# Running the tail of a 16-head attention and its expert layer half by half over the 256 tokens

## The diff under test

The list of pieces now has the stages from `soft_add` to the third norm's transpose twice, once for each half, with pieces of the two halves interleaved. Each half has a PSUM bank of its own for its transposes, output product and gate logits. The softmax sums are taken by GpSimd half by half, the FIRST half's ahead of its share of the LAST half's products. VectorE's first reduction of its own products (`dot_sum` 0) stands ahead of the FIRST half's maxima. Four experts instead of three go to ScalarE, four instead of five to VectorE; the experts are multiplied for the whole FIRST half before the LAST, and then weighed, added and normed half by half. The rms statistics and the gate's softmax are still done once for both halves. Several products on the zero tile are dropped or wait for other signals.

```diff
...
 BY_POOL = 1
-BY_ACT = (2, 3, 4)
+BY_ACT, BY_DVE = (2, 3, 4, 7), (0, 1, 5, 6)
...
           ("project_out", LAST)]
 FEED = ([("qkv", FIRST), ("turn_x", LAST), ("dot", 2), ("qkv", LAST), ("residual1", 0), ("dot_sum", 2), ("dot", 3), ("dot_sum", 3), ("dot", 0), ("dot", 1),
-         ("soft", FIRST), ("dot_sum", 0), ("dot_sum", 1), ("soft", LAST),
-         ("mix", 2), ("mix_sum", 2), ("mix", 3), ("mix_sum", 3), ("mix", 0), ("mix", 1), ("soft_add", 0), ("mix_sum", 0), ("mix_sum", 1), ("soft_rec", 0),
-         ("mix_scale", 0)]
-        + once("turn_mix", "out1", "root2", "turn2", "gate", "gate_norm") + counted("experts", NP))
-SECOND = (once("norm3", "scale3", "turn3", "qkv3") + counted("taylor", H1 // 2)
+         ("dot_sum", 0), ("soft", FIRST), ("soft_add", FIRST), ("dot_sum", 1), ("soft", LAST),
+         ("mix", 2), ("mix_sum", 2), ("mix", 3), ("mix_sum", 3), ("mix", 0), ("mix", 1), ("soft_add", LAST), ("mix_sum", 0), ("soft_rec", 0),
+         ("mix_scale", FIRST), ("turn_mix", FIRST), ("mix_sum", 1), ("out1", FIRST), ("mix_scale", LAST), ("keep_y", FIRST), ("turn_mix", LAST),
+         ("turn2", FIRST), ("out1", LAST), ("keep_y", LAST), ("root2", 0), ("gate", FIRST), ("expert_pair", 0), ("turn2", LAST), ("expert_pair", 1),
+         ("gate", LAST), ("choose", 0)] + [("expert_pair", p) for p in range(2, NE)] + [("weigh_experts", FIRST), ("norm3", FIRST), ("weigh_experts", LAST),
+                                                                                ("norm3", LAST)])
+SECOND = ([("turn3", FIRST), ("turn3", LAST)] + once("qkv3") + counted("taylor", H1 // 2)
           + once("sum3") + [("weigh3", 0), ("keep3", 0), ("weigh3", 1), ("keep3", 1)]
...
-                return bank[3][:, c * E:(c + 1) * E]
-            return (bank[5], bank[4], bank[1], bank[2])[e // 2][:, (c * 2 + e % 2) * E:(c * 2 + e % 2 + 1) * E]
-
-        def weighed(k):
-
-            return ht[:, k].rearrange("p (c e) -> p c e", c=C) if k < 2 else xo[:]
+        def expert_place(by, p, c):
+            return bank[(4, 5, 2, 1)[(c == LAST) * 2 + (by is BY_DVE)]][:, p * E:(p + 1) * E]
+
+        def half_bank(c):
+
+            return bank[7] if c == LAST else bank[6]
+
+        def weighed(k, c):
+
+            return (ht[:, 0].rearrange("p (c e) -> p c e", c=C), ht[:, 1].rearrange("p (c e) -> p c e", c=C), xo, at1)[k][:, c]
 
...
+                elif name == "weigh_experts":
+                    act.wait_ge(gate_ready, 4)
+                    act.wait_ge(we_ps, 4 * nth(n))
+                    for p, expert in enumerate(BY_ACT):
+                        act.activation(weighed(p, n), expert_place(BY_ACT, p, n), idn, scale=gl[:, n, expert:expert + 1]).then_inc(pair_weighed, 1)
...
                 elif name == "soft_add":
+                    pool.wait_ge(l_exp, nth(n))
                     for step, width in enumerate((8, 4, 2, 1)):
-                        src, row = (lg, H0) if step == 0 else (part_sums[(step + 1) % 2], 2 * width)
-                        if step:
-                            pool.wait_ge(l_sum, step)
-                        into = view(part_sums[step % 2] if width > 1 else lsum, 0, [[width, C * H0], [1, width]])
-                        g.tensor_tensor(into, view(src, 0, [[row, C * H0], [1, width]]), view(src, width, [[row, C * H0], [1, width]]),
+                        src, at, row = (lg, n * HH, H0) if step == 0 else (part_sums[(step + 1) % 2], n * H0 * 2 * width, 2 * width)
+                        if step or n == LAST:
+                            pool.wait_ge(l_sum, 4 * (nth(n) - 1) + step)
+                        into = view(part_sums[step % 2] if width > 1 else lsum, n * H0 * width, [[width, H0], [1, width]])
+                        g.tensor_tensor(into, view(src, at, [[row, H0], [1, width]]), view(src, at + width, [[row, H0], [1, width]]),
                                         ALU.add).then_inc(l_sum, 1)
+                elif name == "keep_y":
+                    pool.wait_ge(y_ready, nth(n))
+                    g.tensor_tensor(x2[:, 0, n], x1[:, 0, n], y[:, n], ALU.add).then_inc(x1_sum, 1)
                 elif name == "root2":
                     pool.wait_ge(ss_eps, 1)
                     g.tensor_tensor(rs_b[:, 0], ve_b[:, 0], expo[:, 0:C], ALU.pow).then_inc(rstd_y, 1)
-                elif name == "turn2":
-                    pool.wait_ge(y_ready, 1)
-                    g.tensor_tensor(x2[:, 0], x1[:, 0], y[:], ALU.add).then_inc(x1_sum, 1)
-                elif name == "experts" and n == NP - 1:
-                    for k in range(1, len(BY_ACT)):
-                        pool.wait_ge(pair_weighed, (k + 1) * C)
+                elif name == "weigh_experts":
+                    for k in range(1, 4 if n == FIRST else 3):
+                        pool.wait_ge(pair_weighed, 4 * (nth(n) - 1) + k + 1)
                         if k > 1:
-                            pool.wait_ge(pair_summed, k - 1)
-                        g.tensor_tensor(weighed(0), weighed(0), weighed(k), ALU.add).then_inc(pair_summed, 1)
+                            pool.wait_ge(pair_summed, 3 * (nth(n) - 1) + k - 1)
+                        g.tensor_tensor(weighed(0, n), weighed(0, n), weighed(k, n), ALU.add).then_inc(pair_summed, 1)
...
                     rest(name, n)
 
+            def scale3(c):
...
                 elif name == "mix_scale":
-                    dve.wait_ge(pv_ps, 1)
-                    dve.wait_ge(l_rec, 1)
-                    v.tensor_tensor(view(at1, E, [[D0, H0], [1, D0]]), bank[2][:, 0:E].rearrange("p (h d) -> p h d", d=D0),
-                                    view(lsum, H0, [[1, H0], [0, D0]]), ALU.mult)
-                    dve.wait_ge(pv_sum, 2)
-                    v.tensor_tensor(view(at1, 0, [[D0, H0], [1, D0]]), view(at1, 0, [[D0, H0], [1, D0]]),
-                                    view(lsum, 0, [[1, H0], [0, D0]]), ALU.mult).then_inc(at_ready, 1)
-                elif name == "out1":
-                    dve.wait_ge(fo_ps, 1)
+                    if n == FIRST:
+                        dve.wait_ge(pv_ps, 1)
+                        dve.wait_ge(l_rec, 1)
+                        mixed = bank[2][:, 0:E].rearrange("p (h d) -> p h d", d=D0)
+                    else:
+                        dve.wait_ge(pv_sum, 2)
+                        mixed = view(at1, 0, [[D0, H0], [1, D0]])
+                    v.tensor_tensor(view(at1, n * E, [[D0, H0], [1, D0]]), mixed, view(lsum, n * H0, [[1, H0], [0, D0]]), ALU.mult).then_inc(at_ready, 1)
+                elif name == "keep_y":
+                    dve.wait_ge(fo_ps, nth(n))
                     dve.wait_ge(res_b, 1)
-                    v.tensor_tensor(y[:], b_a[:, S:2 * S].rearrange("p (c e) -> p c e", c=C), xl[:], ALU.add).then_inc(y_ready, 1)
+                    v.tensor_tensor(y[:, n], half_bank(n)[:, P:2 * P], xl[:, n], ALU.add).then_inc(y_ready, 1)
...
+                elif name == "weigh_experts":
+                    k = nth(n)
+                    if n == FIRST:
                         dve.wait_ge(gate_ready, 4)
-                        dve.wait_ge(x1_sum, 1)
-                    for e in (2 * n, 2 * n + 1):
-                        if e in BY_ACT:
-                            continue
-                        k = [x for x in range(NE) if x not in BY_ACT].index(e)
-                        dve.wait_ge(we_ps, n + 1)
-                        for c in range(C):
-                            if k:
-                                dve.wait_ge(acc_e, (k - 1) * C + c + 1)
-                            v.scalar_tensor_tensor(x2[:, 0, c], expert_place(e, c), gl[:, c, e:e + 1],
-                                                   x2[:, 0, c], ALU.mult, ALU.add).then_inc(acc_e, 1)
-                    if n == NP - 1:
-                        dve.wait_ge(acc_e, C * (NE - len(BY_ACT)))
-                        dve.wait_ge(pair_summed, len(BY_ACT) - 1)
-                        v.tensor_tensor(x2[:, 0], x2[:, 0], weighed(0), ALU.add).then_inc(acc_e, 1)
+                    dve.wait_ge(x1_sum, k)
+                    dve.wait_ge(we_ps, 4 * k)
+                    for p, expert in enumerate(BY_DVE):
+                        if p:
+                            dve.wait_ge(acc_e, 4 * (k - 1) + p)
+                        v.scalar_tensor_tensor(x2[:, 0, n], expert_place(BY_DVE, p, n), gl[:, n, expert:expert + 1], x2[:, 0, n],
+                                               ALU.mult, ALU.add).then_inc(acc_e, 1)
+                    if n == LAST:
+                        scale3(FIRST)
+                    dve.wait_ge(acc_e, 4 * k)
+                    dve.wait_ge(pair_summed, 3 if n == FIRST else 5)
+                    v.tensor_tensor(x2[:, 0, n], x2[:, 0, n], weighed(0, n), ALU.add).then_inc(x2_sum, 1)
+                    if n == LAST:
+                        dve.wait_ge(x2_sum, 2)
+                        dve.wait_ge(pair_weighed, 8)
+                        v.tensor_tensor(x2[:, 0, n], x2[:, 0, n], weighed(3, n), ALU.add).then_inc(x2_sum, 1)
```

(117 more changed lines are left out.)

14 lines of the change are left out of this document (2 added, 12 removed).

## The program it belongs to

```
h   = rmsnorm(layernorm(x), gamma1)
q   = (h @ Wq + bq)                       # 16 heads of 8
k,v = split((h @ Wdown + bdown) @ Wup + bup)
att = softmax(einsum('bthd,btgd->bthg', q, k) / sqrt(8))   # over the 16 heads g of the same token
out = einsum('bthg,btgd->bthd', att, v)
y   = layernorm(x) + out @ Wo + bo
h2  = rmsnorm(y, gamma2)
gate = softmax(h2 @ Wg + bg)              # 8 experts
x   = x + y + einsum('btd,edf,bte->btf', h2, We, gate)
n3  = layernorm(x)                        # the third norm, input of the Taylor attention
```

## The kernel as it stood

| what | value |
|---|---|
| time, median of 3 runs | 126.92 us (126.79 to 127.36) |
| the profiled execution: time, span of its slowest core | 126.58 us, 124.5 us |
| spans of the 8 cores | 122.0 to 124.5 us |
| granted TensorE clock of the 8 cores, mean over the span | 0.981 to 1.000 |
| busy in the span: PE, DVE, ACT, POOL | 90%, 57%, 39%, 23% |
| chain that ended last, by engine | PE 52%, DVE 18%, issue 17%, ACT 5%, POOL 3% |

### Its profile

How to read it: one execution, slowest core, us unless ns; L and a number is a source line. 1 busy time by engine, 2 the same in 40 slices (tenths; PEclk the granted TensorE clock), 3 DMA queues, 4 the chain that set the end, 5 groups by cost and what they waited for, 6 DMA issues and landing times.

```text
span 124.5 us, 2658 instructions; the slowest of 8 cores (122.0 to 124.5 us)
## 1 busy us (share of the span) xinstructions
PE 112.2 (90%) x1074; PEld 84.6 (68%) x1074; DVE 70.3 (57%) x188; ACT 49.1 (39%) x121; POOL 28.9 (23%) x48
## 2 busy tenths in 40 slices
PE   5999969999999999899999797879888799999991
PEld 2565846777767875588688496658455687789880
DVE  0530895465571836892999239641044288597851
ACT  4027079788886023010110225027911135853400
POOL 6209995000000001793084043300000200000000
PEclk9999999999999999999999999999999999999998
DMA  3366499971000000000000000000000000000001
GB/s 54 71 91 192 179 320 304 314 314 56 11 0 0 5 5 0 0 0 5 0 0 0 0 0 0 5 0 0 0 0 0 0 5 0 0 3 0 0 0 42
DMA packets 1485, 6.15 MB, mean 49 GB/s; under 512 B 185, under 2 KB 962, under 8 KB 1346
## 3 DMA queue, kind: packets, MB, share of 16 engines
q1 hardware_dynamic: 1250, 5.80, 15.8%
q10 hardware_dynamic: 224, 0.19, 0.6%
HBM read 5.86 MB, written 0.13 MB: 48 GB/s over the span
## 4 chain that ended last, share of the span: by engine, by line
PE 52%; DVE 18%; issue 17%; ACT 5%; POOL 3%; DMA 2%; POOLq 1%; DVEq 0%; ACTq 0%
PE spread L1123 5%; PE bank L1102 5%; PE bank L1362 4%; PE spread L1142 4%; PE bank L1206 3%; PE bank L1337 2%; DMA xin<-x_in_dram 2%; PE bank L1339 2%; PE spread L1034 2%; PE bank L1312 2%; DVE at L853 2%; DVE prod L399 2%; DVE lg L824 2%; PE bank L1313 2%; ACT pm L474 2%
## 5 line engine op out<-in xcount | busy, mean ns | idle before, releaser
L1362 PE MATMUL bank<-idle 128*128 128x256 f32 (+3 forms) x92 | 25.1, 401 | 3.6 <-POOL idle L554 1.3
L1362 PEld LDWEIGHTS bank<-idle 128*128 128x128 f32 x92 | 15.6, 207 | 12.5 <-issue 2.4
L748 DVE TENSOR_REDUCE nmx<-bank 128x2 f32<-128x512 f32 x16 | 10.3, 686 | 7.8 <-PE bank L1110 7.8
L474 ACT ACTIVATE pm<-bank,nmx 128x256 f32<-128x256 f32 x32 | 12.6, 487 | 3.4 <-DVE nmx L748 3.4
L1123 PE MATMUL spread<-w,pm 128*128 128x128 f32 x64 | 9.1, 280 | 1.5 <-ACT pm L474 1.4
L480 ACT ACTIVATE pT<-spread 128x512 f32<-128x512 f32 x16 | 8.9, 595 | 3.3 <-PE spread L1123 3.0
L1102 PE MATMUL bank<-kT,qbd 64*64 64x256 f32 x128 | 9.6, 388 | 0.0
L1123 PEld LDWEIGHTS spread<-w,pm 128*128 128x128 f32 x64 | 6.9, 140 | 2.6 <-ACT pm L474 2.2
L597 POOL TENSOR_TENSOR rs_b<-ve_b,expo 128x1 f32<-128x1 f32 x2 | 1.1, 570 | 29.3 <-DVE ve_b L794 28.8
L1110 PEld LDWEIGHTS bank<-tkw,qr 64*64 64x64 f32 x128 | 5.0, 133 | 1.9
L1142 PE MATMUL spread<-pT,tv 128*64 128x128 f32 x64 | 5.9, 286 | 0.0
(11 more groups left out here) (273 smaller groups left out, 226.1 us busy)
## 6 DMA issues: line engine op xcount, KB each, us to landing
w<-wpack_dram SPq DMA_DIRECT2D x1, 3944.0 KB, 17.1
tv<-rel_v_rows_dram SPq DMA_DIRECT2D x1, 736.0 KB, 7.3
r<-rpack_dram SPq DMA_DIRECT2D x1, 264.0 KB, 7.5
w<-wpack_dram SPq DMA_DIRECT2D x1, 263.0 KB, 5.5
r<-rpack_dram SPq DMA_DIRECT2D x1, 136.0 KB, 5.9
out_dram<-xo SPq DMA_DIRECT2D x2, 64.0 KB, 1.6
w<-wpack_dram SPq DMA_DIRECT2D x1, 125.0 KB, 3.6
w<-wpack_dram ACTq DMA_DIRECT2D x1, 125.0 KB, 4.6
```

The costliest lines, as they stand in the source:

```text
L474: a = act.activation(pm[:, s % 2, c, j], score_banks[s % 2][c][:, j * S:(j + 1) * S], exp, bias=nmx[:, i:i + 1])
L748: v.tensor_reduce(nmx[:, i:i + 2], score_banks[n % 2][c][:].rearrange("p (j k) -> p j k", j=2), AX_X, ALU.max, negate=True).then_inc(max_r ...
L1362: mm(bank_[:, 0:cols], idle[:, 0:P], idle[:, 0:cols], start=True, stop=True)
```

## Forecast, written ahead of the run

No engine was taken as full: one dependent chain hopping between engines, mostly on VectorE, bounds the time. 1.6 + 1.1 - 1.4 = 1.3 us off 126.9 gives 125.6 us, range 124.5 to 126.6.

## On the chip

Change in run time: -0.79%.

The changed kernel took 125.96 us (median of 7 runs), the kernel before 126.94 us (7 runs): 0.98 us less. The ratio is 0.9921, with a 95% interval of 0.9898 to 0.9944, that is 0.7 to 1.3 us faster. The profiled execution had a span of 124.1 us on its slowest core, against 124.5 us.

A forecast was written before the change was run, and what follows sets the result against it.

The forecast's parts named there:

- the softmax term: Head attention softmax up to the scaled mix of the LAST half, claimed to come 1.6 us earlier.
- The first part: Softmax up to the last logits: a reduction in VectorE's idle time and two zero products less, 2.2 us earlier.
- the loss behind it: Between last logits and mix: seven zero products make TensorE's mix sums end some 0.5 us too late for VectorE.
- my price of 0.52 us for one: Ahead of TensorE's mix sums: cost of one zero product, taken from ten that took 5.22 us.
- the further 1.0 us: Mix sums: zero products hold them up by another 1.0 us, part of the slower case at 128.2 us; slower had 0.08.
- Output and gate: From the scaled mix to the gate weights: 5.2 us instead of 6.3, so 1.1 us off.
- The gain that I named: Output and gate: transposes, evictions and output products of one half instead of two behind the last scale, 1.1 us off.
- Experts and norm: From the gate weights to the third projections: 8.4 us instead of 7.0, 1.4 us given back.
- the way to end slower: Expert tail costs 3 us, not 1.4, as GpSimd and VectorE wait at each half; part of 128.2 us, slower 0.08.
- a shorter last transpose: Last transpose of the third norm: 0.3 us saved, already netted in the 1.4 us given back.

The follow-up runs named there:

- the softmax part alone: The kernel before with only the change's own-reduction move, softmax sums by half and fewer zero products, the rest left whole: 125.06 us, ratio 0.9804.
- the kernel with the tail of before: The changed kernel up to the gate weights, then experts and third norm whole again, three experts on ScalarE and five on VectorE: 125.16 us.
- The kernel with the tail reordered: The changed kernel with the LAST half's experts weighed ahead of the FIRST half's last add and norm, two zero products fewer: 125.17 us, ratio 0.9759.

## Afterwards

### Why the prediction was right in its total and wrong in its terms

All stages here are counted from VectorE's first product of the head attention, which takes out when the inputs arrived. The third projections are the first products behind the third norm; zero products are the ones on the zero tile.

The main cause of the measured 0.98 us is the softmax part: with that part alone in the kernel before, the third projections start 2.24 us earlier, and nothing behind loses it. Halving the output and gate stages adds 0.55 us on top. Halving the expert and norm tail gives 2.11 us back: from the gate weights to the third projections it takes 9.13 us (29.71 - 20.58) instead of 7.02 (30.39 - 23.37). That leaves 0.68 us in the traces, against a measured 0.7 to 1.3 us. The other 0.3 us stand in no stage. In six of 13 executions of the kernel before, the slowest core had a mean clock of 0.973 and a span of 124.8 to 125.0 us, where the core with the latest inputs and a clock of 0.996 had 124.5; in the five quickest of the changed kernel its clock was 0.986 to 0.998. The clock may account for the 0.3 us; no run isolates it.

The prediction was 125.6 us, as 1.6 us off in the softmax, 1.1 off in output and gate, 1.4 given back in the tail. The time measured was 125.96. The signs were right and the total lay within the range, but all three terms were off, and the sum of the traces was half of the 1.3 us forecast. That the total came so near was partly luck: the softmax term was 0.46 us too small, the other two were 0.37 and 0.71 us too hopeful, and the 0.3 us outside the stages made up part of the rest.

- **Softmax, 1.6 us predicted, 2.06 us measured** until the LAST half's mix is scaled. The first part was sized rightly: 2.2 us predicted and 2.24 measured until the LAST half's maxima are subtracted. In the traces 1.10 us of it is the earlier start of the first maxima, since TensorE's sums end earlier without two zero products between them, and 1.14 us is the reduction that no longer stands between the two maxima. The step that failed was the loss behind it. I said that seven zero products ahead of TensorE's mix sums would cost VectorE 0.5 us (2.2 less 0.5 is 1.7, not the 1.6 that I wrote). They took 3.29 us, not the 3.6 that my price of 0.52 us for one gives, and VectorE waited 0.15 us; the further 1.0 us that I had named as a risk there did not come.
- **Output and gate, 1.1 us predicted, 0.73 us measured** (5.56 us instead of 6.29; against the softmax part alone it is 0.55, as the halved order scales the mix 0.18 us later). The gain that I named, the shorter chain of one half, failed: it gave 0.06 us. From the scaled mix to the LAST half's output sum almost nothing was won: 2.08 us instead of 2.14. The transpose of a half is shorter, but it started 0.6 us after its input was there, because two zero products stood ahead of it on TensorE, and the FIRST half's transpose stood ahead of its output product. I had taken the half's chain as if the engine were free. The other 0.67 us came from what I had not named: ScalarE squares the FIRST half before the LAST half's output sum is there, so VectorE starts on the rms statistics 0.58 us after that sum instead of 1.25 us.
- **Experts and norm, 1.4 us given back predicted, 2.11 us measured.** This term was mis-sized most. I had added up the work of GpSimd and VectorE and left out that they wait for one another; I had named that wait only as the way to end slower, at 3 us, and it was there in part. Slower adds on VectorE were not in my sum either: in the order by halves each needs its neighbour's result, and four take 1.51 us, starting 0.39 us apart, where four took 1.13 us before. With three of the four adds of each half left out of the sum, and the dependence with them, they started 0.26 us apart, yet the scaled norm came no earlier, since VectorE then waited 0.46 us for GpSimd. And I had credited 0.3 us for a shorter last transpose, where the stage took 1.10 us instead of 0.97, as seven zero products stood ahead of it. With two of them fewer it took 0.75 us.
- **What the tail's loss is made of.** With the LAST half's experts weighed ahead of the FIRST half's norm, on both engines, the scaled norm comes 1.42 us earlier, at 27.19 instead of 28.61 us. That is the cost of the order. Each engine goes strictly through its list, VectorE idled 0.95 us for GpSimd's sums, and GpSimd idled 1.40 us for the FIRST norm while the LAST half's products lay ready. What is left against the tail of before, 6.60 us instead of 6.05, is what halving costs in that order, and 0.13 us is the transpose. The 0.55 us hold the waits of each add for its neighbour, the doubled small instructions and the other division of the experts (four and four instead of three and five); no run here takes these apart. 1.42, 0.55 and 0.13 make the 2.11 within rounding. With this order the kernel took 0.9759 of the time before.

The Trainium skill, page "VectorE: DVE Perf Modes", section "The DRAIN you can't avoid", reports that copies on VectorE took the same time with a semaphore after each as with one at the end. The runs here agree with that in one case and not in the other. One weighed add on 128x128 elements started 0.26 us after the other, where it did not wait at all and also where it waited for the one before last. Where it waited for its direct neighbour, whose result it needed, it was 0.39 us. The measurement decides for this kernel.

### What to carry to other kernels

Before work is split in halves, ask for each engine what stands ahead of the second half in its queue: here finishing the first half before starting the second cost 1.42 us, since two in-order engines waited for each other while inputs lay ready. Filling VectorE's idle stretch with a reduction that is needed anyway, and taking two zero products out between TensorE's sums, were together worth 2.24 us, about half each as the traces add up; no run takes the two apart. A change of several parts should be run part by part, as one part can hide most of another's gain. Where input arrival or a clock moves the span of single cores, count the stages from one fixed instruction in every core.

### What the runs showed of the hardware that was not expected

The granted clock fell in some cores, and not on a whole die at once. In core 3 of the kernel before its mean was 0.69 from 78 to 82 us, and the third projections started 0.26 us later there. In core 4 of the changed kernel, after TensorE had idled 1.42 us, the same fourteen instructions on the zero tile took 4.66 us instead of 2.98, and the third projections started 1.7 us late. The timeline of TensorE in that core, and its windows (length, busy times, then the clock):

```profile
75.95 0.33 PE L1263 MATMUL spread<-w,hb 128*128 128x128 f32 x1 [1.42 <-DVE hb L807]
76.12 4.66 PE L1379 MATMUL bank<-idle 128*128 128x256 f32 x14
```

```profile
74.00:78.00 4.00, 2.58 (x8) 1.82 (x9) 3.16 (x12) 0.28 (x1) 1.90 (x4) 0.78 0.00 0
78.00:82.00 4.00, 3.63 (x14) 2.87 (x14) 0.35 (x2) 0.28 (x1) 0.10 (x1) 0.80 0.02 4
```

These means lie between the full level of 2.4 GHz and the half one of 1.2 GHz. In the seven other cores TensorE had the same idle time, and the same instructions took 2.98 us, so the idle time alone does not decide it, and no run here isolates what does.

The lower clock of the last stages is another case: 0.81 in two windows of 8 us on end, with TensorE busy throughout, in two cores of one die, in the kernel with the tail of before. The kernel with the tail reordered shows the same in two cores of the other die (45.2 us from the third projections to the end, instead of 42.3). Executions with two or more cores below a mean of 0.97 were 7 of the 20 of the kernel before that ran beside the experiments, 1 of 7 of the changed one, 3 of 5 with the softmax part alone, 4 of 4 with the tail of before, 1 of 4 with the experts' dependence removed, 9 of 11 with two zero products fewer and 4 of 6 with the tail reordered; what brings it on is open. The Trainium skill, page "TensorE: Matmul & The Clock Gate", section "Seeing it yourself", tells of a limiter that holds a die at 13/16 of the clock, which is 0.81. The number agrees with the rows; that it takes the whole die does not, as two other cores of that die stayed at a mean of 1.000 in the same execution.
